# A gated attention and expert kernel on Trainium2: the second norm's rows on ScalarE, and a new order of VectorE's value sums and TensorE's products

**Trace summary.** One profiled execution on the slowest core, in us unless ns is written; L12 is line 12 of the kernel. 1 busy time (PEld: TensorE's weight loads), 2 busy tenths in 40 slices (PEclk: granted clock), 3 DMA queues, 4 the chain that ended last, 5 costly groups with the idle time before them and its releaser, 6 DMA issues.

```text
span 764.2 us, 12814 instructions
## 1 busy us (share of the span) xinstructions
PE 693.4 (91%) x4381; PEld 592.6 (78%) x4381; DVE 633.0 (83%) x927; ACT 392.4 (51%) x699; POOL 422.0 (55%) x304
## 2 busy tenths in 40 slices
PE   6739999999999889889999999999977899999996
PEld 4428878787878778657788888888866899989996
DVE  3788999999999964789999999999877867677653
ACT  2313443344443321247777777777634575555643
POOL 3788888888888881414998666666021311110000
PEclk9968999999999999989999999999999999999999
DMA  9501010101127012140544426000010101000000
GB/s 277 211 16 40 29 29 27 27 27 37 46 51 336 8 62 70 35 166 20 195 169 188 187 72 243 27 28 22 15 35 15 49 21 56 29 28 8 16 15 21
DMA packets 28642, 56.43 MB, mean 74 GB/s; under 512 B 3408, under 2 KB 24656, under 8 KB 27440
## 3 DMA queue, kind: packets, MB, share of 16 engines
q1 hardware_dynamic: 23408, 47.64, 17.5%
q0 software_dynamic: 1872, 5.11, 2.4%
q10 hardware_dynamic: 3312, 3.02, 1.2%
HBM read 48.55 MB, written 7.21 MB: 73 GB/s over the span
## 4 chain that ended last, share of the span: by engine, by line
PE 49%; DVE 19%; POOL 12%; issue 10%; ACT 7%; DMA 2%; DVEq 0%; SPq 0%; POOLq 0%; ACTq 0%
PE bank L750 19%; PE bank L741 16%; PE bank L1002 9%; POOL PRODV L624 8%; PE bank L758 4%; DVE PRODQ L1577 2%; POOL PRODV L626 2%; DVE SLOT_r L1965 2%; DVE bank L1586 2%; DVE PRODV_r L1965 2%; DVE bank L1667 2%; DVE STC L2053 1%; ACT L1477 1%; ACT XS L1477 1%; ACT L1297 1%
## 5 line engine op out<-in xcount | busy, mean ns | idle before, releaser
L624 POOL TENSOR_TENSOR PRODV<-SHARED 128x2048 f32<-128x2048 f32 x32 | 144.6, 4519 | 30.4 <-DVE bank L1667 25.0
L741 PE MATMUL bank<-ROWS,SLOT 128*128 128x128 f32 x1024 | 123.1, 280 | 0.0
L741 PEld LDWEIGHTS bank<-ROWS,SLOT 128*128 128x128 f32 x1024 | 120.7, 195 | 0.8
L717 POOL TENSOR_TENSOR RS<-VE,MHALF 128x2 f32<-128x2 f32 x16 | 13.1, 818 | 151.2 <-DVE VE L2060 151.2
L626 POOL TENSOR_TENSOR PRODV<-PRODV 128x1024 f32<-128x1024 f32 x32 | 74.8, 2337 | 2.5
L1586 DVE TENSOR_REDUCE bank<-PRODQ 128x256 f32<-128x4096 f32 x16 | 70.7, 4419 | 0.1
L1577 DVE TENSOR_TENSOR PRODQ<-bank,SHARED 128x4096 f32<-128x4096 f32 x16 | 70.6, 4413 | 0.0
L1965 DVE TENSOR_TENSOR PRODQ_r<-SLOT,ROWS_r 128x1024 fp32r<-128x1024 f32 x44 | 63.5, 1473 | 0.7 <-ACT ROWS_r L1384 0.6
L641 POOL DMA_INDIRECT XS<-normal_rows,INV x23 | 26.8, 1164 | 64.6 <-PE bank L758 42.9
L741 PE MATMUL bank<-SLOT,HA 128*128 128x256 f32 x256 | 58.3, 381 | 2.4 <-DVE HA L1775 2.4
L1965 DVE TENSOR_TENSOR W_r<-SLOT,PRODQ_r 128x1024 fp32r<-128x1024 f32 x44 | 58.6, 1332 | 1.7 <-ACT PRODQ_r L1351 1.7
(11 more groups left out here) (275 smaller groups left out, 1914.0 us busy)
## 6 DMA issues: line engine op xcount, KB each, us to landing
SLOT<-wexp SPq DMA_DIRECT2D x9, 3072.0 KB, 11.5
ROWS<-xT SPq DMA_DIRECT2D x16, 128.0 KB, 2.3
SHARED<-ctxT SPq DMA_DIRECT2D x16, 128.0 KB, 2.4
X<-x SPq DMA_DIRECT2D x16, 128.0 KB, 2.4
normal_rows<-ROWS SPq DMA_DIRECT2D x16, 128.0 KB, 1.7
WET<-ctxT SPq DMA_DIRECT2D x4, 512.0 KB, 8.4
out<-X SPq DMA_DIRECT2D x16, 128.0 KB, 1.7
expert_rows<-YS ACTq DMA_DIRECT2D x12, 128.0 KB, 1.7
```

The source lines that it names most:

```text
L624: gp.tensor_tensor(o, pr, v, ALU.mult).then_inc(s["av_prod"], 1)
L741: last = pe.matmul(dst, lhs(k), rhs(k), start=(k == 0), stop=(k == chunks - 1))
```

**Timings so far.**

| what | value |
|---|---|
| time, median of 3 runs | 765.23 us (764.88 to 766.99) |
| time of the profiled execution | 766.02 us |
| its span | 764.2 us |
| PE busy | 693.4 us (91%) |
| DVE busy | 633.0 us (83%) |
| POOL busy | 422.0 us (55%) |
| ACT busy | 392.4 us (51%) |
| score products, first and last start | 13.2 and 258.8 us, 16 of them |

**Reference program.**

```python
def _layernorm(x, axis=-1, eps=1e-05):
    m = jnp.mean(x, axis=axis, keepdims=True)
    v = jnp.var(x, axis=axis, keepdims=True)
    return (x - m) / jnp.sqrt(v + eps)

# L0_xattn: each token attends over its own 16 x 16 elements by heads
Q = (x @ Wq.T).reshape(b, length, N_HEADS, D_K).swapaxes(-2, -1)      # K, V from the context
qk = jnp.einsum('blih,bljh->blij', Q, K) / jnp.sqrt(D_K)
attn = jax.nn.softmax(qk, axis=-1)
valued = jnp.einsum('blij,bljh->blih', attn, V)
return valued.swapaxes(-2, -1).reshape(b, length, d) @ Wo.T
# L0_ffn: shared geglu + the chosen one of 8 experts
shared = geglu(xf, w1s, w2s, w3s)
idx = jnp.argmax(xf @ Wg, axis=-1)
# layers
x = x + jnp.tanh(g_xattn[0]) * _L0_xattn_ref(_layernorm(x), ctx_1024, ...)
x = x + jnp.tanh(g_ffn[0]) * _L0_ffn_ref(_layernorm(x), ...)
x = x + jnp.tanh(g_xattn[1]) * _L1_xattn_ref(ctx_1024, ctx_1024, _layernorm(x), ...)
x = x + jnp.tanh(g_ffn[1]) * _L1_ffn_ref(_layernorm(x), ...)
```

**Patch.** ScalarE makes the scaled rows of the second norm in place of VectorE: first the negated mean, then that times the reciprocal root, as a bias, then one activation over the 128x256 rows with a scale and a bias for each row. The semaphore for the rows counts three a tile now. On VectorE the residual's addition stands ahead of the second half's `mult`, the softmax sums ahead of the second norm's guard, and the first value sum right behind that guard; the addition of the shared expert stands ahead of the division. On TensorE the output product stands behind the shared expert's second half, and the queries behind the transpose of the scaled rows. The drain has the same new order on ScalarE and VectorE.

```diff
--- before.py
+++ after.py
@@ -472,7 +472,7 @@
 
             def keep_rows(n):
 
-                sp.wait_ge(s["xn2_ready"], n + 1)
+                sp.wait_ge(s["xn2_ready"], 3 * n + 3)
                 sp.dma_start(xs[n * P:(n + 1) * P, :], XH[:, n % 2, :]).then_inc(xh_out[n % 2], 16)
 
             for t in range(3, T):
@@ -629,7 +629,7 @@
                             first_root(t0)
                         if hf == 0 and isinstance(n, int) and n == T - 1:
                             second_root(T - 2)
-                            gp.wait_ge(s["xn2_ready"], T - 1)
+                            gp.wait_ge(s["xn2_ready"], 3 * (T - 1))
 
             sweep_a(gp, step)
             second_root(T - 1)
@@ -806,7 +806,7 @@
 
             def normal_rows(t3):
 
-                pe.wait_ge(s["xn2_ready"], num(t3) + 1)
+                pe.wait_ge(s["xn2_ready"], 3 * num(t3) + 3)
                 flip(PB[3], XH[:, t3[1], :], s["x2T_done"])
 
             def gate(t3):
@@ -818,9 +818,10 @@
                 t0, t3, t4 = of(0), of(3), of(4)
                 if t3 is not None:
                     attended(t3)
-                    out_rows(t3)
                 if t4 is not None:
                     up_half(t4, 1)
+                if t3 is not None:
+                    out_rows(t3)
                 if t0 is not None and first(t0, 1):
                     warm(PB[0], 8)
                     pe.wait_ge(exact, 6)
@@ -837,14 +838,14 @@
                         pe.wait_ge(s["kv_sb"], n)
                     product(PB[4][:, :], lambda k: CTX[:, t0[1], k, :], lambda k: WKV0[:, k, :], KD,
                             s["kv_done"])
-                    if not first(t0, 1):
-                        queries(t0)
                     if first(t0, 2) and not first(t0, 1):
                         pair_products()
                 if t4 is not None:
                     down_rows(t4)
                 if t3 is not None:
                     normal_rows(t3)
+                if t0 is not None and not first(t0, 1):
+                    queries(t0)
                 if t3 is not None:
                     gate(t3)
                     up_half(t3, 0)
@@ -1237,6 +1238,30 @@
                 act.activation(AT[:, :, :].rearrange("p k t -> p (k t)"), PB[3][:, 0:D], ACT.Copy)\
                     .then_inc(s["aT_sb"], 1)
 
+            def less_mean(t3):
+
+                n3 = num(t3)
+                act.wait_ge(s["ln2_agg"], n3 + 1)
+                if not first(t3, 1):
+                    act.wait_ge(s["xn2_ready"], 3 * n3)
+                act.activation(MV[:, 0, 0:1], MV[:, 1, 0:1], ACT.Identity, scale=-1.0).then_inc(s["xn2_ready"], 1)
+
+            def scaled_rows(t3):
+
+                n3 = num(t3)
+                act.wait_ge(s["ln2_rstd"], n3 + 1)
+                act.wait_ge(s["xn2_ready"], 3 * n3 + 1)
+                act.activation(MV[:, 0, 1:2], MV[:, 0, 0:1], ACT.Identity, scale=MV[:, 1, 3:4])\
+                    .then_inc(s["xn2_ready"], 1)
+                if not first(t3, 2):
+                    act.wait_ge(s["x2T_done"], n3 - 1)
+                    act.wait_ge(xh_out[t3[1]], 16 * t3[0])
+                act.wait_ge(s["xn2_ready"], 3 * n3 + 2)
+                if not isinstance(n3, int):
+                    act.sem_inc(held, 1)
+                act.activation(XH[:, t3[1], :], X[:, n3, :], ACT.Identity, scale=MV[:, 1, 3:4],
+                               bias=MV[:, 0, 1:2]).then_inc(s["xn2_ready"], 1)
+
             def normal_rows(t3):
                 act.wait_ge(s["x2T_done"], num(t3) + 1)
                 act.activation(X2T[:, t3[1], :, :].rearrange("p k t -> p (k t)"), PB[3][:, 0:D], ACT.Copy)\
@@ -1287,6 +1312,8 @@
                         act.activation(TG[:, :], GATE[:, :], ACT.Tanh).then_inc(tanh_s, 1)
                     elif first(t0, 2):
                         pair_products()
+                if t3 is not None:
+                    less_mean(t3)
                 if t1 is not None:
                     n1 = num(t1)
                     act.wait_ge(s["shifted"], n1 + 1)
@@ -1297,8 +1324,8 @@
                     act.activation(PR[:, t1[1], :], SC[:, :], ACT.Exp, scale=ROW1[:, t1[1], 3:4])\
                         .then_inc(s["exp_done"], 1)
                 if t3 is not None:
+                    scaled_rows(t3)
                     normal_rows(t3)
-                if t3 is not None:
                     logits(t3)
                 if t0 is not None and first(t0, 2) and not first(t0, 1):
                     fold_up()
@@ -1325,11 +1352,15 @@
                 gelu(a, 0)
                 attended(b)
                 gelu(a, 1)
+                less_mean(b)
+                scaled_rows(b)
                 normal_rows(b)
                 logits(b)
                 gelu(b, 0)
                 attended(c)
                 gelu(b, 1)
+                less_mean(c)
+                scaled_rows(c)
                 normal_rows(c)
                 logits(c)
                 gelu(c, 0)
@@ -1602,6 +1633,8 @@
 
             def moments(t, r, nm):
 
+                if not first(t, 1):
+                    dve.wait_ge(s["xn2_ready"], 3 * num(t))
                 hold(s[nm + "_stats"], num(t) + 1)
                 dve.bn_aggr(MV[:, r, 0:2], ST[:, r, :]).then_inc(s[nm + "_agg"], 1)
 
@@ -1642,37 +1675,30 @@
                 dve.tensor_reduce(SM[:, 1, :], PR[:, t2[1], :].rearrange("p (i j) -> p i j", i=DK),
                                   AX.X, ALU.add).then_inc(s["sums"], 1)
 
-            def normal_rows(t3):
-
-                n3 = num(t3)
-                dve.wait_ge(s["ln2_rstd"], n3 + 1)
-                if not first(t3, 2):
-                    dve.wait_ge(s["x2T_done"], n3 - 1)
-                    dve.wait_ge(xh_out[t3[1]], 16 * t3[0])
-                dve.tensor_scalar(XH[:, t3[1], :], X[:, n3, :], MV[:, 1, 0:1], MV[:, 1, 3:4],
-                                  ALU.subtract, ALU.mult).then_inc(s["xn2_ready"], 1)
-
             def shares(t2):
 
                 dve.wait_ge(s["sums"], num(t2) + 1)
                 dve.reciprocal(RI[:, :], SM[:, 1, :]).then_inc(s["recip"], 1)
 
+            AOV = AOP.rearrange("p (i h) -> p i h", i=DK)
+
+            def value_sums(t2, hf):
+
+                H2 = NH // 2
+                dve.wait_ge(s["av_half"], 2 * num(t2) + hf + 1)
+                dve.tensor_reduce(
+                    AOV[:, :, hf * H2:(hf + 1) * H2],
+                    PRODV[:, :].rearrange("p (f i h j) -> p f i h j", f=2, i=DK, h=H2)
+                    [:, hf, :, :, 0:DK // 2], AX.X, ALU.add).then_inc(s["av_read"], 1)
+
             def attended(t2):
 
                 n2 = num(t2)
-                aov = AOP.rearrange("p (i h) -> p i h", i=DK)
-                H2 = NH // 2
-                for hf in range(2):
-                    dve.wait_ge(s["av_half"], 2 * n2 + hf + 1)
-                    dve.tensor_reduce(
-                        aov[:, :, hf * H2:(hf + 1) * H2],
-                        PRODV[:, :].rearrange("p (f i h j) -> p f i h j", f=2, i=DK, h=H2)
-                        [:, hf, :, :, 0:DK // 2], AX.X, ALU.add).then_inc(s["av_read"], 1)
                 dve.wait_ge(s["av_read"], 2 * n2 + 2)
                 dve.wait_ge(s["recip"], n2 + 1)
                 if not first(t2, 1):
                     dve.wait_ge(s["aT_done"], n2)
-                dve.tensor_tensor(AO[:, :].rearrange("p (i h) -> p i h", i=DK), aov,
+                dve.tensor_tensor(AO[:, :].rearrange("p (i h) -> p i h", i=DK), AOV,
                                   spread(RI[:, :].rearrange("p (i o) -> p i o", o=1), 2, NH),
                                   ALU.mult).then_inc(s["a_ready"], 1)
 
@@ -1691,32 +1717,34 @@
                     mult(t4, 0)
                 if t1 is not None:
                     score_sums(t1)
+                if t3 is not None:
+                    add_attended(t3)
                 if t4 is not None:
                     mult(t4, 1)
-                if t3 is not None:
-                    add_attended(t3)
                 if t3 is not None:
                     hold(s["x1_ready"], num(t3) + 1)
                     stats(t3, 1, "ln2")
                 if t1 is not None:
                     row_max(t1)
+                if t0 is not None:
+                    guarded_first(t0)
                 if t3 is not None:
                     moments(t3, 1, "ln2")
                 if t1 is not None:
                     shift(t1)
+                if t2 is not None:
+                    exp_sums(t2)
                 if t3 is not None:
                     guarded(t3, 1, "ln2")
-                if t0 is not None:
-                    guarded_first(t0)
                 if t2 is not None:
-                    exp_sums(t2)
+                    value_sums(t2, 0)
+                if t2 is not None:
+                    value_sums(t2, 1)
                     shares(t2)
-                if t3 is not None:
-                    normal_rows(t3)
+                if t4 is not None:
+                    add_shared(t4)
```

(6 more changed lines are left out.)

**After the run.** The edit saved 1.5% of the run time.

| | before | after |
|---|---|---|
| time, median | 765.33 us (764.88 to 766.99, 4 runs) | 754.37 us (752.15 to 754.77, 4 runs) |
| ratio to before | 1 | 0.9847, 95% interval 0.9822 to 0.9872 |
| span of the profiled execution | 764.2 us | 753.0 us |
| first and last start of a score product | 13.20, 258.84 us | 12.96, 246.19 us |
| mean tile, over the last 11 starts | 16.67 us | 15.76 us |

The mean tile is the distance of the fifth start (75.46 and 72.88 us) from the last, divided by 11. The gain lies wholly in the pipeline: 245.64 us between the first and the last product fell to 233.23 us, 12.4 us less, 10.1 us of it in the last 11 tiles and 2.3 us in the first four. The start is 0.2 us earlier, the drain with the routing 1.5 us longer, the rest the same: together the 11.2 us between the spans.

A forecast was written before the change was run, and what follows sets the result against it. The prediction took a new loop of 16.1 us through VectorE, ScalarE and TensorE to set the tile, not VectorE's own work. It summed 765.2 - 5.2 (tiles) + 1 (drain) = 761.0 us, range 755.5 to 765.5.

The forecast's parts named there:

- the drain: GpSimd's last value product starts an estimated 1.2 us later, behind a Gelu on ScalarE; about 1 us reaches the end.
- the length of the new tile: Pipelined first part: a tile set by a loop of 16.1 us, about 0.4 us less than now over some 13 tiles.
- VectorE's wait: First part: VectorE waits 0.68 us a tile for GpSimd's root before scaling the rows; the change removes this wait.
- one of TensorE's two: First part: TensorE stands idle about 0.48 us a tile for the copied transpose; the change gives it work to cover waits.
- VectorE's own part: First part: freed of scaling and wait, about 1.1 us a tile, VectorE alone would need about 15.6 us.
- The new loop: First part: product, shift, exponential, ScalarE's activations, flip and queries close a loop of 16.1 us that sets the tile.

**Why the prediction was wrong.**

**What was forecast and what came.** The forecast was 761.0 us, a gain of about 4 us, from a tile 0.4 us shorter over 13 tiles and 1 us lost in the drain. Measured were 754.37 us against 765.33 us: the direction was right, the size less than half. The step that failed is the length of the new tile: it was put at 16.1 us, entered in the sum as 0.4 us less than before, and measured 15.76 us, 0.91 us less.

**The main cause of the gain: two limits lifted together.** Before, a tile took 16.67 us, and two engines were full or nearly full in it. VectorE had its work and a wait of up to 0.9 us for GpSimd's root, ahead of the value sum that frees GpSimd's buffer. TensorE had its work and two waits of 0.47 us for transposes that ScalarE copies. These are the waits of the kernel before from 75 to 246 us, 11 tiles:

```profile
DVE ROWS L1652 <- POOL MV L557: 6.4, 10, 0.9
PE bank L741 <- ACT ROWS L1237: 5.2, 11, 0.5
PE bank L741 <- ACT ROWS L1242: 5.2, 11, 0.5
```

The runs show both limits. With ScalarE's rows and VectorE's new order but TensorE's old one the tile took 16.41 us and the ratio to before was 0.9978. With TensorE's new order alone it took 16.68 us, ratio 1.0007. With both it took 15.76 us, ratio 0.9847. Either part alone gives almost nothing, together they give 10.1 us in 11 tiles. TensorE's own work was 15.46 us a tile with the new order or the old: 16.41 us less 0.95 us of waits with the old one, 15.76 us less 0.30 us with the new one. The prediction named VectorE's wait and one of TensorE's two, and put no price on TensorE's: it took TensorE's new order as help for an engine that would not bind, where most of the gain doesn't come without that order. VectorE's own part was put at about 15.6 us; by the prediction's own terms it is 15.5 us (16.63 less 1.1), and in the change it is 15.1 us, 15.76 us less 0.69 us of waiting. Of the moves on VectorE only the residual's addition was tried by itself, so how the others share VectorE's relief stays open.

**The new loop was there, but shorter.** The prediction said that a loop would close: score product, shift, exponential, scaled rows, transpose, queries, and the next score product. That was right: VectorE waits in each of the 11 tiles for the queries, 7.6 us in all. Its length was put at 16.1 us and came out as 15.89 and 15.67 us in turn. For the longer of the two:

| piece | forecast | measured |
|---|---|---|
| score product to the end of the shift | 11.8 us | 11.54 us |
| to the end of the exponential | 1.97 us | 1.98 us |
| small and large activation | 0.8 us | 0.98 us |
| to the end of the transpose | 0.5 us | 0.49 us |
| to the end of the queries, and VectorE's start | 1.03 us | 0.90 us |

The first piece was taken over from the old tile. The change also moves the residual's addition ahead of a product, so that the statistics behind it no longer stand 0.15 us waiting for it; with the addition put back alone this piece was 11.79 us again and the mean tile 15.98 us, 0.22 us longer. In the shorter tiles this piece is 11.46 us and the next one 1.84 us, as the table load starts 0.03 us behind the shift instead of 0.17 us. TensorE's loads for the queries overlap the transpose, which took 0.1 us off the last piece. Only ScalarE's two activations were longer. The large one took 0.60 us, the exponential of as many elements 0.51 us; the Trainium skill (ScalarE: Activation LUTs, What ACT_TABLE_LOAD costs) states that each operand given per row adds about 93 ns, and this trace agrees: the exponential has a scale of that kind, the large activation a scale and a bias, and of the two small ones the first has neither and took 0.19 us, the second a scale and took 0.28 us.

**An arithmetic slip on top.** 16.1 us against the 16.63 us that the prediction itself named is 0.53 us a tile, not 0.4 us. The true difference of the means was 0.91 us. And the gain came over 15 steps, since the first four tiles brought 2.3 us as well: 12.4 us in all, where 5.2 us stood in the sum. Of the 7.2 us between them the slip is 1.7 us (13 times 0.13), the length of the tile 4.9 us (13 times 0.38), and the remaining 0.6 us are the two steps more, which bring less each.

**That the loop would set the tile was right, but opening it gains nothing.** In the change TensorE waits 0.30 us a tile for the scaled rows and VectorE 0.69 us for the queries, so neither is full and the loop of 15.76 us is the limit. With the queries put back to their early place, which opens the loop, the tile was 15.94 us: TensorE then has one wait of 0.47 us back on top of its 15.47 us of work and is the limit. TensorE's own work is only 0.3 us shorter than the loop.

**The drain** was foreseen: from the last score product to the routing's table of rows it took 1.46 us more, where 1 us was forecast. GpSimd's last value product waits 1.61 us for rows that stand behind a Gelu on ScalarE, where it had waited 0.53 us: 1.08 us more, forecast as 1.2 us. It starts 1.71 us later after the last score product than before (24.80 against 23.09 us), so 0.63 us had been lost ahead of that wait, which the forecast did not count. With TensorE's old order put back the drain was as long (1.55 us more than before). With TensorE's new order alone it was 1.64 us longer too, but for another reason: there the granted clock was 0.66 over 5 us of the drain, and a group of 16 products took 5.41 us instead of 3.72 us.

**What the move to ScalarE is worth.** It is not the 0.41 us taken off VectorE. With the rows left on VectorE between the two value sums, and GpSimd's value product held back until they are written, the kernel took 751.25 us, ratio 0.9827 (0.9779 to 0.9875), not to be told from the change. Without that hold the same kernel took 784.89 us, because the scaling then ran into GpSimd's product and took 4.5 us instead of 0.4 us in every second tile from 120 us on. So ScalarE's rows buy freedom from that collision without a hold on GpSimd. Their longer drain isn't shown to be a loss against the held kernel: its drain took 57.24 us from the last score product to the table of rows, against 56.67 us in the change, with a granted clock of 0.67 over 5 us of it. In the kernel before, the scaling stood ahead of the value sums that give GpSimd its buffer back, so the two could not meet.

**What to carry to other kernels.**

When two engines are both full in a pipelined tile, price a change for each engine by itself: its work and its waits, as if the others were free. The new tile is the longest of what is left, here 15.1 us for VectorE, 15.5 us for TensorE and 15.8 us for the loop between them, and each half tried alone looks worthless. When an instruction moves to another engine or another place, walk the loop that it closes piece by piece in the new order, and don't take a stretch over from the old order if the change also reorders within it. Before a VectorE operation from SBUF to SBUF is moved, look at what GpSimd runs at that moment.

**What the runs showed of the hardware.**

A VectorE scaling of 128x256 fp32 elements with two operands per row, SBUF to SBUF, took 0.40 to 0.41 us alone. It took 4.48 to 4.61 us when it started 0.03 to 0.16 us behind a GpSimd product of 128x2048 elements (six times), and ended 0.16 us after it; held apart from it, it took 0.41 us again. The trace counts the blocked time as busy time of VectorE, so it shows in the longest duration of the group (402 ns least, 4605 ns most), not among the waits. The Trainium skill (SBUF — State Buffer, Who interferes with whom) states that a `tensor_scalar` can enter a mode of two ports, and that in such a mode whichever of VectorE and GpSimd issues first gets the shared pair of ports for its whole instruction and blocks the other. The trace agrees for GpSimd first, where a lead of 0.03 us was enough; no run shows this pair in the other order. The value sums, reductions of 128x1024 elements each, didn't collide: in the drain of the kernel before one took 1.22 us beside a running GpSimd product and the next 1.23 us with GpSimd idle. The same section states that `tensor_reduce` never contends on trn2.

In the kernel with the scaled rows on VectorE between the two value sums, TensorE stood idle 3.93 us for a blocked scaling. Its granted clock was 0.60 over the next 8.1 us, and 1.00 behind that; a group of 32 products took 5.53 us in that stretch and 3.82 us ahead of it. The tile with the collision took 20.48 us and the one behind it 17.25 us, 5.2 and 2.0 us more than an undisturbed one of that kernel (15.24 us).
